# The broadcast feed-forward stage with its state turned over the partitions

**Profiler page.** How to read it: one execution, slowest core, us unless ns; L and a number is a source line. 1 busy time by engine, 2 the same in 40 slices (tenths; PEclk the granted TensorE clock), 3 DMA queues, 4 the chain that set the end, 5 groups by cost and what they waited for, 6 DMA issues and landing times. The chain is left out here.

```text
span 1270.9 us, 15624 instructions; the slowest of 8 cores (1254.6 to 1270.9 us)
## 1 busy us (share of the span) xinstructions
PE 898.0 (71%) x5192; PEld 443.0 (35%) x5192; DVE 922.8 (73%) x1512; ACT 666.5 (52%) x1252; POOL 403.9 (32%) x377
## 2 busy tenths in 40 slices
PE   2777778877345576775889567788766685868957
PEld 1233333333122122322543223445435552326524
DVE  5557777586688689889788768978859786754650
ACT  2667544574456166665497455543655423853521
POOL 3511121221355054443555333300000005952800
PEclk9668788898578798887899789999887786988969
DMA  9200000000463011013931100001220002423500
GB/s 214 60 0 1 26 9 17 18 17 18 139 184 100 34 34 35 26 35 128 295 99 34 58 1 18 1 1 67 100 99 21 1 1 90 149 70 111 158 9 17
DMA packets 27105, 79.14 MB, mean 62 GB/s; under 512 B 4593, under 2 KB 6258, under 8 KB 23058
## 3 DMA queue, kind: packets, MB, share of 16 engines
q1 hardware_dynamic: 20610, 67.38, 16.8%
q10 hardware_dynamic: 6416, 10.76, 3.5%
HBM read 69.20 MB, written 0.52 MB: 55 GB/s over the span
## 5 line engine op out<-in xcount | busy, mean ns | idle before, releaser
L288 POOL TENSOR_SCALAR ss_below<-ss_unit 128x1024 uint8<-128x1024 f32 x256 | 289.6, 1131 | 487.6 <-PE psum L314 416.5
L311 PE MATMUL psum<-ss_stack,ss_minus 128*64 128x512 f16 x1024 | 238.4, 431 | 152.3 <-ACT ss_error L358 120.3
L394 DVE TENSOR_REDUCE ss_errors<-ss_error 128x16 f32<-128x1024 f32 x256 | 299.8, 1211 | 43.6 <-ACT ss_error L358 39.0
L358 ACT ACTIVATE ss_error<-psum 128x512 f32<-128x512 f32 x512 | 273.1, 604 | 71.5 <-PE psum L314 46.4
L314 PE MATMUL psum<-ss_below,ss_add 128*64 128x512 fp8e4 x1024 | 236.2, 425 | 0.0
L311 PEld LDWEIGHTS psum<-ss_stack,ss_minus 128*64 128x64 f16 x1024 | 70.5, 118 | 308.5 <-issue 242.5
L314 PEld LDWEIGHTS psum<-ss_below,ss_add 128*64 128x64 bf16 x1024 | 74.0, 120 | 32.0 <-issue 18.9
L2281 POOL CAST gq_ident<-ident 128x128 f16<-128x128 f32 x1 | 0.3, 289 | 232.0 <-POOLq L64 232.0
L776 PE MATMUL psum<-gat_probs_t,gat_feat 128*64 128x512 f32 (+1 forms) x128 | 53.1, 566 | 12.8 <-ACT gat_sum_t L888 12.8
L1832 DVE MAX8 th_top<-th_work 128x8 f32<-128x512 f32 x80 | 54.8, 685 | 0.1
L1834 DVE MATCH_REPLACE8 th_work<-th_top,th_work 128x512 f32<-128x512 f32 x80 | 54.0, 675 | 0.0
(11 more groups left out here) (441 smaller groups left out, 1857.6 us busy)
## 6 DMA issues: line engine op xcount, KB each, us to landing
ss_w<-in_w_quantised SPq DMA_DIRECT2D x16, 512.0 KB, 4.1
ss_stack<-ss_halves ACTq DMA_DIRECT2D x64, 128.0 KB, 2.4
bf_whole<-in_d_w SPq DMA_DIRECT2D x4, 1024.0 KB, 5.7
le_store<-in_d_w SPq DMA_DIRECT2D x4, 1024.0 KB
lw_wq<-in_Wq SPq DMA_DIRECT2D x4, 1024.0 KB, 7.6
out_weights<-in_Wo SPq DMA_DIRECT2D x4, 1024.0 KB, 7.1
ss_w<-in_w_quantised SPq DMA_DIRECT2D x4, 1024.0 KB, 4.7
ss_unit<-in_w_quantised SPq DMA_DIRECT2D x4, 1024.0 KB, 5.3
```

The costliest lines, as they stand in the source:

```text
L288: self.nc.gpsimd.tensor_scalar(self.below[:, n % self.RING, :], self.unit[:, g % self.UNITS, :], -1.0 / (FIRST + s), QMAX, ALU.mult, ALU.a ...
L311: nc.tensor.matmul(acc[half(row), :], self.minus[:], self.stack[:, g % self.UNITS, row, at], start=True, stop=False)
L358: self.nc.scalar.activation(self.error[:, n % self.ERRORS, k * 512:(k + 1) * 512], self.psum[:, self.bank_of[2 * n + k], :], ACT.Square, b ...
L394: nc.vector.tensor_reduce(self.errors[:, g % 2, :, s], self.blocks(self.error[:, n % self.ERRORS, :]), AX.X, ALU.add).then_inc(self.summed, 1)
```

**Timings so far.**

| what | value |
|---|---|
| the profiled execution, its own time | 1272.73 us |
| span of the profiled core | 1270.9 us |
| spans of the 8 cores | 1254.6 to 1270.9 us |
| busy over the span: TensorE, VectorE, ScalarE, GpSimd | 71%, 73%, 52%, 32% |
| the four refinement steps in the trace (start of L1314 to end of L1335) | 436.2 to 565.4 us |
| granted TensorE clock from 441 to 473, 505, 537 and 566 us | 0.89, 0.91, 0.82, 0.94 of full speed |
| VectorE, ops on 512 values per step: L1334, L1287, L1292, L1295, L1296, L1327, mean | 0.67, 0.68, 0.53, 0.68, 1.04, 0.67 us |

**Task.**

```python
x_norm = layer_norm(x, in_gamma, in_beta)
thought = x_norm[:, -1, :] @ agg_w + agg_b
for _ in range(4):
    t = layer_norm(thought, pn_gamma, pn_beta)          # mean and variance over 512 values
    t = gelu(t @ d1_w + d1_b, approximate=False)        # 512 -> 2048
    thought = thought + (t @ d2_w + d2_b)               # 2048 -> 512
broadcast = (thought @ bc_w + bc_b)[:, None, :]
out = x + sigmoid(x @ gate_w + gate_b) * broadcast
return layer_norm(out, out_gamma, out_beta)
```

**Patch.** The state is kept as four columns over 128 partitions (`state`). The sums for mean and variance are made by a product with a matrix whose entries are all -1/512, followed by a reduction over four columns; everything of the four norms of the loop is done on [128, 4] tiles. The product that adds up the state's increment has the copied tile as its weights and a column of ones as its moving data, so that its result is in columns. Gamma, beta and the bias of the second product are loaded in columns. Two search slots of TensorE move from behind the increment's product to places after each small product, and one search slot of ScalarE moves ahead of its square root.

```diff
-        rows1 = st.sbuf("bf_rows1", [1, 7, D])
-        IN_G, IN_B, AGG_B, PN_G, PN_B, D2_B, BC_B = range(7)
+        rows1 = st.sbuf("bf_rows1", [1, 4, D])
+        IN_G, IN_B, AGG_B, BC_B = range(4)
+        columns = st.sbuf("bf_columns", [P, 3, DC])
+        PN_G, PN_B, D2_B = range(3)
...
+        minus_mean = st.sbuf("bf_minus_mean", [P, P])
+        state = st.sbuf("bf_state", [P, DC])
+        centred = st.sbuf("bf_centred", [P, DC])
+        squares = st.sbuf("bf_squares", [P, DC])
+        biased = st.sbuf("bf_biased", [P, DC])
+        moment = st.sbuf("bf_moment", [P, 2])
+        sdp = st.sbuf("bf_sdp", [P, 2])
+        rsp = st.sbuf("bf_rsp", [P, 1])
...
-                for k, name in enumerate(("in_gamma", "in_beta", "agg_b", "pn_gamma", "pn_beta", "d2_b", "bc_b")):
+                for k, name in enumerate(("in_gamma", "in_beta", "agg_b", "bc_b")):
                     sp.dma_start(rows1[:, k, :], w[name].partition_broadcast(1)).then_inc(loaded, 16)
+                for k, name in enumerate(("pn_gamma", "pn_beta", "d2_b")):
+                    sp.dma_start(columns[:, k, :], w[name].rearrange("(c p) -> p c", p=P),
+                                 allow_slow_non_contiguous=True).then_inc(loaded, 16)
...
+                nc.gpsimd.memset(minus_mean[:], -1.0 / D)
...
                     last.then_inc(turned_mm, 1)
...
-                    pe.wait_ge(turned_ready, n + 1)
...
                 turn(0)
+                pe.wait_ge(turned_ready, 1)
                 rows(turned, agg, DC)
+                turn(1)
...
                 for s in range(STEPS):
-                    turn(s + 1)
+                    pe.wait_ge(state_ready, s + 1)
+                    if s == 0:
+                        pe.wait_ge(filled, 1)
+                    nc.tensor.matmul(psum[:, SMALL, 0:DC], minus_mean[:], state[:], start=True, stop=True).then_inc(mean_mm, 1)
+                    search.slots(search.pe_slot, pe, 1 if s else 0)
+                    pe.wait_ge(squares_ready, s + 1)
+                    nc.tensor.matmul(psum[:, SMALL, DC:2 * DC], minus_mean[:], squares[:],
+                                     start=True, stop=True).then_inc(var_mm, 1)
+                    search.slots(search.pe_slot, pe, 1 if s else 0)
+                    pe.wait_ge(turned_ready, s + 2)
...
                     pe.wait_ge(wide_copied, 2 * s + 2)
-                    nc.tensor.matmul(psum[0:1, SMALL, :], all_ones[:], wide[:], start=True, stop=True).then_inc(rows_mm, 1)
-                    search.slots(search.pe_slot, pe, ROW_SLOTS)
-                turn(STEPS + 1)
+                    for k in range(DC):
+                        last = nc.tensor.matmul(psum[:, SMALL, k:k + 1], wide[:, k * P:(k + 1) * P], all_ones[:],
+                                                start=True, stop=True)
+                    last.then_inc(rows_mm, 1)
+                    search.slots(search.pe_slot, pe, ROW_SLOTS - (2 if s < STEPS - 1 else 0))
+                pe.wait_ge(state_ready, STEPS + 1)
                 pe.wait_ge(bc_loaded, 16)
-                rows(turned, bc, DC)
+                rows(state, bc, DC)
...
                 for n in range(STEPS + 2):
+                    search.slots(search.act_slot, act, 1 if n > 2 else 0)
                     act.wait_ge(var1_ready, n + 1)
-                    nc.scalar.activation(sd1[:, 0:1], sd1[:, 1:2], ACT.Sqrt).then_inc(sd1_ready, 1)
+                    held = sd1 if n < 2 else sdp
+                    nc.scalar.activation(held[:, 0:1], held[:, 1:2], ACT.Sqrt).then_inc(sd1_ready, 1)
                     if n > 2:
-                        search.slots(search.act_slot, act, ROW_SLOTS)
+                        search.slots(search.act_slot, act, ROW_SLOTS - 1)
...
-                def copy_turned(n):
-                    dve.wait_ge(turned_mm, n + 1)
-                    if n in (0, STEPS + 1):
-                        nc.vector.tensor_copy(turned[:], psum[:, SMALL, 0:DC]).then_inc(turned_ready, 1)
-                    else:
-                        if n == 1:
-                            dve.wait_ge(filled, 1)
-                        chain.done(nc.vector.tensor_copy(turned_parts[:, :, 0], psum[:, SMALL, 0:DC]))
-                        nc.vector.tensor_tensor(turned_parts[:, :, 1], psum[:, SMALL, 0:DC], turned_parts[:, :, 0],
-                                                ALU.subtract).then_inc(turned_ready, 1)
+                def norm_state(s):
+
+                    dve.wait_ge(state_ready, s + 1)
+                    dve.wait_ge(mean_mm, s + 1)
+                    chain.done(nc.vector.tensor_reduce(moment[:, 0:1], psum[:, SMALL, 0:DC], AX.X, ALU.add))
+                    chain.done(nc.vector.tensor_scalar(centred[:], state[:], moment[:, 0:1], None, ALU.add))
+                    nc.vector.tensor_tensor(squares[:], centred[:], centred[:], ALU.mult).then_inc(squares_ready, 1)
+                    chain.done(nc.vector.tensor_tensor(biased[:], state[:], columns[:, D2_B, :], ALU.add))
+                    dve.wait_ge(var_mm, s + 1)
+                    chain.done(nc.vector.tensor_reduce(moment[:, 1:2], psum[:, SMALL, DC:2 * DC], AX.X, ALU.add))
+                    nc.vector.tensor_scalar(sdp[:, 1:2], moment[:, 1:2], -1.0, 1e-6, ALU.mult, ALU.add).then_inc(var1_ready, 1)
+                    dve.wait_ge(sd1_ready, s + 3)
+                    newton(rsp[:], sdp[:, 1:2], sdp[:, 0:1], rsp[:])
+                    chain.done(nc.vector.scalar_tensor_tensor(centred[:], centred[:], rsp[:, 0:1], columns[:, PN_G, :],
+                                                              ALU.mult, ALU.mult))
+                    chain.done(nc.vector.tensor_tensor(centred[:], centred[:], columns[:, PN_B, :], ALU.add))
+                    chain.done(nc.vector.tensor_copy(turned_parts[:, :, 0], centred[:]))
+                    nc.vector.tensor_tensor(turned_parts[:, :, 1], centred[:], turned_parts[:, :, 0],
+                                            ALU.subtract).then_inc(turned_ready, 1)
 
                 norm1(0, thought, x_last, 1e-5)
                 norm1(1, normed, thought, 1e-6)
                 scaled(IN_G, IN_B)
-                copy_turned(0)
+                dve.wait_ge(turned_mm, 1)
+                nc.vector.tensor_copy(turned[:], psum[:, SMALL, 0:DC]).then_inc(turned_ready, 1)
                 dve.wait_ge(rows_mm, 1)
-                chain.done(nc.vector.tensor_tensor(thought, psum[0:1, SMALL, :], rows1[:, AGG_B, :], ALU.add))
+                nc.vector.tensor_tensor(normed, psum[0:1, SMALL, :], rows1[:, AGG_B, :], ALU.add).then_inc(normed_ready, 1)
+                dve.wait_ge(filled, 1)
+                dve.wait_ge(turned_mm, 2)
+                nc.vector.tensor_copy(state[:], psum[:, SMALL, 0:DC]).then_inc(state_ready, 1)
                 for s in range(STEPS):
-                    norm1(s + 2, normed, thought, 1e-6)
-                    scaled(PN_G, PN_B)
-                    copy_turned(s + 1)
+                    norm_state(s)
...
-                    chain.done(nc.vector.tensor_tensor(thought, thought, rows1[:, D2_B, :], ALU.add))
...
-                    chain.done(nc.vector.tensor_tensor(thought, thought, psum[0:1, SMALL, :], ALU.add))
-                nc.vector.tensor_copy(normed, thought).then_inc(normed_ready, 1)
-                copy_turned(STEPS + 1)
+                    nc.vector.tensor_tensor(state[:], biased[:], psum[:, SMALL, 0:DC], ALU.add).then_inc(state_ready, 1)
```

More of the change, by code:

```diff
@@ L1130, in broadcast_ffn_stage @@
         bc_ready = st.sem("bf_bc_ready")
+        state_ready = st.sem("bf_state_ready")
+        mean_mm = st.sem("bf_mean_mm")
+        squares_ready = st.sem("bf_squares_ready")
+        var_mm = st.sem("bf_var_mm")
         bcast_mm = st.sem("bf_bcast_mm")
```

**Outcome.** New time over old: 0.9911, so faster.

The changed kernel took 1259.96 us (median of 7 runs, 1258.05 to 1281.66), the kernel before 1270.89 us (median of 7 runs, 1269.30 to 1275.23). The ratio is 0.9911, with a 95% interval of 0.9892 to 0.9931: faster by 0.9%, 10.9 us by the medians.

The account below looks back on a forecast made before the run. VectorE was taken to set the stage's pace. Savings of 1.6 + 1.6 + 3 + 0 + 2.6 + 1.5 = 10.3 us at best were cut to 8 us, giving 1266 us, range 1258 to 1274; chance of faster by over 0.5%: 0.57.

Parts of the forecast that it names:

- the norms: The loop's four norms, state's addition to end of the two parts: 0, 1.6, 1.6 and 3 us saved.
- the bias addition: Second product's bias addition, 0.67 us, moves under a wait: 2.6 us saved over four steps.
- the end of the chain: The final copy and transposes go: about 1.5 us saved.
- The deduction: 8 us taken, not 10.3: summing product loads four weight tiles, and the search's two banks make TensorE late.
- The ordinary norm: New chain of 15 small operations, ScalarE wait and two TensorE trips takes 4.9 us: 1.6 us saved per ordinary step.
- The last norm: Last of four norms, where VectorE waited 2.77 us for TensorE's search work: about 3 us saved.
- The first norm: First norm gains nothing: its one-row addition and the transposes stay in front.
- The way to a slower kernel: Search slot between small matmuls waits for ScalarE; trips 2 us or more, chain 7.5, kernel 1278 us; slower: chance 0.07.

**Why the prediction was right where it was, and where it missed.**

The forecast was 1266 us (1258 to 1274), faster; the kernel took 1259.96 us. The direction, the bottleneck and the range held. The central figure was 6 us too high, in two parts. About 3.1 us is the time it was counted from: 1274.0 us, a median of three runs, where the median of seven came to 1270.89 us. The other 2.9 us is the gain, forecast at 8 us and measured at 10.9 us.

That the 8 us came as near as they did is partly luck. The terms that the forecast named promised 10.3 us and gave 8.3: the norms 4.9 us of 6.2, the bias addition 2.3 of 2.6, the end of the chain 1.1 of 1.5. The deduction of 2.3 us hid this, for it was made for two causes that hardly showed. The other 2.6 us of the gain stand in no term: 1.1 us in a stretch of the search's own work, 0.2 us elsewhere in the stage, and 1.3 us outside it that is not assigned.

**The main cause.** The kernel became faster because VectorE, which sets the pace of most of this stage, has less to do in it: 25.91 us busy instead of 30.38 in one step, after operations on one partition of 512 values, 0.53 to 1.41 us each, became operations on four columns, most of them 0.15 to 0.18 us. The stage is 9.6 us shorter. With 16 additions of 512 values put into the changed kernel where nothing needs their result, the stretches that hold them grew by 11.43 us and the kernel was no faster than the one before (ratio 1.0024, 0.9996 to 1.0052). They grew by 3.70 to 3.97 us in each of the last three steps and by nothing in the first, where VectorE had been waiting 3.07 us for ScalarE. With only one search slot of TensorE and one of ScalarE moved the kernel took 1.0036 (1.0011 to 1.0061) of the time before.

**The slots are a condition of the gain, not its source.** The diff's two small lines on slots look like housekeeping. With three operations of 512 values left out of each step and the slots left alone, the stage became 4.6 us shorter (one execution); with the slots moved as well it became 10.0 us shorter and the kernel took 1260.52 us. Without the move VectorE only arrives earlier at a wait: 4.46 us for the transposes in the fourth norm of the profiled core, some of it at TensorE's lower clock, against 0.50 us with it.

**The ordinary norm.** Forecast: 15 small operations at 0.2 us, 0.27 us for the square root, two trips over TensorE of 0.7 and 0.9 us, 4.9 us in all, 1.6 us saved. Measured: 5.35 us, and in the third norm 4.42 us on two of the eight cores; in the mean 1.2 us saved in the second norm and 1.5 in the third. The trips cost 1.21 and 0.47 us, 1.68 us together, so their sum was right and its parts were not. The first trip has a search slot of TensorE in front of it; in the first norm, which has none, and on the two cores where that slot was done before VectorE came, the trip cost 0.55 us. The slot in front of the second product costs nothing, because the squares arrive after it. The rest of the miss is one subtraction of the mean that took 0.61 us instead of 0.2.

**The last norm.** Forecast: about 3 us saved, since VectorE waited 2.77 us for the transposes there. Measured: 1.95 us in the mean, from 7.30 to 5.35 us. The 2.77 us were those of the profiled core. TensorE's rows of that core before the change:

```profile
529.72 0.41 PE L314 MATMUL psum<-ss_below,ss_add 128*64 128x512 fp8e4 x2
533.28 0.45 PE L311 MATMUL psum<-ss_stack,ss_minus 128*64 128x512 f16 x2 [3.15 <-ACT ss_error L358]
533.50 0.66 PE L314 MATMUL psum<-ss_below,ss_add 128*64 128x512 fp8e4 x2
533.88 0.69 PE L311 MATMUL psum<-ss_stack,ss_minus 128*64 128x512 f16 x2
```

and ScalarE's of the same time, which show what held it:

```profile
529.44 1.28 ACT L1247 ACT_TABLE_LOAD   x1
531.33 0.20 ACT L1247 ACTIVATE bf_sd<-bf_sd 1x1 f32<-1x1 f32 x1 [0.61 <-DVE bf_sd L1289]
531.34 1.10 ACTq L332 DMA_DIRECT2D ss_stack<-ss_halves  x2
532.54 3.10 ACT L358 ACTIVATE ss_error<-psum 128x512 f32<-128x512 f32 x6 [1.01 <-issue]
```

TensorE waits 3.15 us for ScalarE, which loads a table, waits for the variance and issues two transfers. Then TensorE does its slots at half the clock, ahead of the transposes: 0.69 us for a pair of products that took 0.41. The windows view of that core (ahead of the wait, in it, after it) gives the granted clock in the third figure from the end:

```profile
529.08:530.13 1.05, 1.05 (x8) 0.31 (x8) 1.05 (x2) 1.03 (x2) 0.30 (x1) 1.00 0.92 355
530.20:533.20 3.00, 0.00 (x0) 0.00 (x0) 2.42 (x10) 1.39 (x4) 1.04 (x1) 1.00 0.24 58
533.50:536.50 3.00, 3.00 (x16) 1.32 (x12) 0.90 (x2) 2.14 (x5) 1.04 (x1) 0.50 0.05 13
```

A clock of 0.50 is the 1.2 GHz level of 2.4 GHz. This happened on four of the eight cores, whose fourth norm took 8.05 us; on the other four, one of which waited 3.05 us and kept a clock of 1.00, it took 6.55 us. So 1.5 us of the 2.77 us go with the clock, on half of the cores, and a figure read from one core's longest wait was too large for the mean. The Trainium skill, "ScalarE: Activation LUTs", section "What ACT_TABLE_LOAD costs", gives about 1283 ns for a table load; the 1.28 us here agree.

**The first norm.** Forecast: nothing. Measured: 0.27 us saved.

**The bias addition.** Forecast: 2.6 us over four steps. Measured: 2.34 us.

**The end of the chain.** Forecast: about 1.5 us for the final copy and transposes. Measured: 1.09 us, because VectorE then waits for TensorE's product instead, 3.40 us on six of the cores, where before it waited 1.97 us for the transposes and 0.87 us for the product.

**The deduction, the step that had the mechanism wrong.** The prediction took 8 us instead of the 10.3 us of its terms, since the summing product loads four tiles of weights and since two banks of the search would make TensorE late. The first cost next to nothing: the summing product takes 1.05 us instead of 1.02. Of the second one place shows something: in the second step VectorE waits about 1.25 us for that product on six of the eight cores, where it waited at most 0.47 us before. Over the four steps the stretch that holds this wait, from the hidden layer's low part to the state's addition, is as long as it was, 46.60 us instead of 46.69. The banks are four, not two. Another stretch, from the two parts to the hidden layer's reduction, was 1.12 us shorter, which no term had: most of it is one operation of the search, 0.42 us on seven cores instead of 1.14. The stage gained 9.6 us and the kernel 10.9.

**The way to a slower kernel.** The prediction's strongest case against itself was that the search slot between the two small products would wait for ScalarE, so that each trip cost 2 us or more. It did not wait: TensorE's timeline in the fourth norm after the change shows the slot between the two small products (L1228, L1231) without any wait.

```profile
529.19 0.39 PE L1228 MATMUL psum<-bf_state,bf_minus_mean 128*128 128x4 f32 x2
529.50 0.41 PE L311 MATMUL psum<-ss_stack,ss_minus 128*64 128x512 f16 x2
...
530.17 0.39 PE L314 MATMUL psum<-ss_below,ss_add 128*64 128x512 fp8e4 x2
530.74 0.39 PE L1231 MATMUL psum<-bf_squares,bf_minus_mean 128*128 128x4 f32 x2 [0.18 <-DVE bf_squares L1337]
532.45 0.41 PE L311 MATMUL psum<-ss_stack,ss_minus 128*64 128x512 f16 x2 [1.32 <-ACT ss_error L358]
```

Two free banks and ScalarE's slot ahead of its square root let it run at once; only the third slot waits for ScalarE, 1.32 us, and it stands behind both products, where it was done before the two parts were ready.

**What to carry to other kernels.**

Where one engine works through background slots and a serial chain in one order, an operation taken from it can be worth its own time, on the chain or off it. It is worth nothing where the engine has a wait behind it that takes up the time, so look for such waits stretch by stretch. Before cutting, look also at what the other engines have queued ahead of the next link: time cut on one engine can turn into a wait for another one that is itself held by a third, and then the slots must be moved along with the cut. Look at a wait on every core before pricing it, since the longest one may stand on some cores only, and measure the time before as often as the time after.

**What the runs showed of the hardware.**

Most of VectorE's operations on 128x4 values took 0.15 to 0.18 us, nearly what one on a single value took before (0.14 to 0.15 us), against 0.68 us for an addition of 512 values on one partition.

Beside GpSimd even one of VectorE's small operations takes longer. The subtraction of the mean on 128x4 values took 0.23 us in the first norm, where GpSimd does nothing, and mostly 0.61 us in the three later norms. GpSimd's rows of the third norm on the profiled core, and then GpSimd's and VectorE's on a core where the subtraction began later within GpSimd's instruction:

```profile
502.49 1.04 POOL L288 TENSOR_SCALAR ss_below<-ss_unit 128x1024 uint8<-128x1024 f32 x1 [0.64 <-PE psum L314]
503.79 1.04 POOL L288 TENSOR_SCALAR ss_below<-ss_unit 128x1024 uint8<-128x1024 f32 x1 [0.25 <-PE psum L314]
```

```profile
496.96 1.04 POOL L288 TENSOR_SCALAR ss_below<-ss_unit 128x1024 uint8<-128x1024 f32 x1 [0.30 <-PE psum L314]
497.70 0.33 DVE L1336 TENSOR_SCALAR bf_centred<-bf_state,bf_moment 128x4 f32<-128x4 f32 x1
```

On the profiled core GpSimd's instruction ends at 503.53 us, and the subtraction, begun at 502.95 us, at 503.56 us. On the other core they end at 498.00 and 498.03 us, and the subtraction took only 0.33 us. In all 24 later norms of the eight cores it ends 0.01 to 0.03 us after GpSimd's instruction, which is what a hold until GpSimd is through would give; no run tested it by itself. Not every operation is stretched: the small reduction from PSUM, begun at 504.30 us on the profiled core, stands wholly inside GpSimd's next instruction and took 0.16 us, as in the first norm. The Trainium skill, "GPSIMD Engine Reference", section "1. Specifications", says that the SBUF interfaces are shared with VectorE and contended by instructions with two SBUF inputs or in a two-port mode. The one-row addition of beta before the change has two such inputs. It took 1.41 us in all 16 cases in which GpSimd was running when it began and 0.68 us in the others, which agrees.

The granted clock is not a matter of the wait alone. In the fourth norm before the change TensorE stood idle for 2.81 to 3.17 us on the eight cores, and its clock fell to the lower level on four of them, those that waited 3.15 us or more. With three operations left out of each step it stood idle for 2.81 to 2.83 us there, and its pairs of products then took 0.64 to 0.67 us on seven cores and 0.41 us on one.
